# Setup of a vision-tower kernel by groups of three tiles, with the load queues rearranged

### Which function is being tuned?

```python
# 8 images of 32 x 32 patches, 29 features; D = 128
h = x @ W + position_table                      # tokens
h = concat([cls_tok, h])                        # 1025 tokens
n = layernorm(h)
# first attention: 8 heads of 64, values of 128 a head
q, k, v = n @ Wq, n @ Wk, n @ Wv
scores = q @ k.T / sqrt(64)                     # a score that is 0 becomes -1e9
o = softmax(scores) @ v
h = h + layernorm(o @ Wo + bo + n) * gamma + beta
# expert lookup: 8 heads, 64 keys on 2 sides, top 16 of 16 x 16, gelu, two embedding tables
h = h + lookup(layernorm(h), W_q, keys, down_embed, up_embed)
# second attention: one head of 128; the row with the smallest row sum of image 0 is zeroed
h = h + attention(layernorm(h), kernel)
# routed attention: a small router on the mean token picks one of 3 sets of weights
h = h + routed(layernorm(h), r_w1, r_b1, r_w2, r_b2, wq, wk, wv, wo)
```

### What does the change do?

The position table moves from SyncE's queue to ScalarE's, ahead of the weights for values and output, which are issued behind the first patch copies. SyncE loads the first image, then the query and key weights, then the peer image into a place of its own. The image is loaded by groups of three tiles with three neighbouring rows of x in each partition, and the copy out of PSUM puts the tokens back in order. Tokens, statistics, normalisation and transposes go group by group; the Newton steps of the inverse root are still one for all nine tiles. The identity matrix is built by VectorE. The first jobs are reordered (two of the weight products, the query, three keys, two weight products), each with a staging place of its own; the query's moves stay on SyncE's queue, and the keys' twelve moves become four, each three chunks long, on ScalarE's. The peer's tokens and the residual with the bias come behind the first keys. The loads of the later stages, before issued in the setup, are issued two groups at a time behind the stream's own moves.

```diff
 
 def lookahead_jobs():
 
-    jobs = [(-1, 0, "k", 0, c) for c in range(NC)] + [(-1, 0, "q", 0, 0)] + [(-1, 0, "m", 0, c) for c in range(4)]
+    jobs = [(-1, 0, "m", 0, c) for c in range(2)] + [(-1, 0, "q", 0, 0)] + [(-1, 0, "k", 0, c) for c in range(NC)]
+    jobs += [(-1, 0, "m", 0, c) for c in range(2, 4)]
     for s in range(STREAM + LAST_SLOTS):
...
 FIRST_JOBS = sum(job[0] < 0 for job in JOBS)
+FIRST_BANKS = (6, 7, 6, 7, 0, 1, 6, 7)
+FIRST_PAIRS = 1 + NC
+LOOKUP_LOADS = {n: tuple(range(2 * n, 2 * n + 2)) for n in range((8 + SINGLES) // 2 + 1)}
...
     n = pairs_before(i)
-    return 16 * sum(moves_of(k) for k in range(i + 1) if is_pair(JOBS[k]) and (n - pairs_before(k)) % STAGED == 0)
+    return 16 * sum(moves_of(k) for k in range(FIRST_JOBS, i + 1)
+                    if is_pair(JOBS[k]) and (n - pairs_before(k)) % STAGED == 0)
+
+
+def staged_at(i):
+
+    return pairs_before(i) % FIRST_PAIRS if i < FIRST_JOBS else (pairs_before(i) - FIRST_PAIRS) % STAGED
...
         else:
-            banks_.append(i)
+            banks_.append(FIRST_BANKS[i])
...
+        pt_at = nc.lookup_mloc(pt_whole).addr
+        first_high = nc.alloc_sbuf_tensor_at("first_high", [128, FIRST_PAIRS, CH], FR, offset=pt_at)
+        first_rest = nc.alloc_sbuf_tensor_at("first_rest", [128, FIRST_PAIRS, CH], FR, offset=pt_at + 4 * FIRST_PAIRS * CH)
...
+        xin_peer = wexp[:, 0, :, :].rearrange("p t c -> p (t c)")[:, 0:NT * F].rearrange("p (t f) -> p t f", f=F)
...
-            sp.dma_start(base[:], pe.rearrange("(t p) d -> p t d", p=T)).then_inc(cls_loaded, 16)
             sp.dma_start(w_tok[:], W).then_inc(tok_w_loaded, 16)
             xs = x.rearrange("b h w f -> b (h w) f")
 
-            def load_image(b):
-
-                xb = xs[b, :, :]
-                sp.dma_start(xin[1:T, 0, :], xb[0:T - 1, :]).then_inc(x_loaded, 16)
-                sp.dma_start(xin[:, 1:NT - 1, :], xb[T - 1:T * (NT - 1) - 1, :]
-                             .rearrange("(t p) f -> p t f", p=T)).then_inc(x_loaded, 16)
-                sp.dma_start(xin[0:LAST, NT - 1, :], xb[T * (NT - 1) - 1:SEQ - 1, :]).then_inc(x_loaded, 16)
+            def load_image(b, dst):
+
+                rows = xs[b, :, :]
+                for c in range(NC):
+                    def part(p, end, j, j_end):
+
+                        first = CH * c + 3 * p + j - 1
+                        count = (end - p) * (j_end - j)
+                        sp.dma_start(dst[p:end, 3 * c + j:3 * c + j_end, :].rearrange("p j f -> p (j f)"),
+                                     rows[first:first + count, :].rearrange("(p j) f -> p (j f)", j=j_end - j)
+                                     ).then_inc(x_loaded[b][c], 16)
+
+                    part(int(c == 0), T - int(c == NC - 1), 0, 3)
+                    if c == 0:
+                        part(0, 1, 1, 3)
+                    if c == NC - 1:
+                        part(T - 1, T, 0, 2)
 
             sp.wait_ge(xin_zero, 1)
-            load_image(0)
-            sp.wait_ge(cls_loaded, 16)
-            sp.dma_start(base[0:1, 0, :], cls_tok[0, :, :]).then_inc(cls_loaded, 16)
-
-            def load(dst, src):
-
-                NLOAD[0] += 16
-                sp.dma_start(dst, src).then_inc(loaded, 16)
-
-            load(w_k0[:], Wk)
-            load(w_q0[:], Wq)
-
-            sp.wait_ge(xT_ps, 1)
-            load_image(1)
+            load_image(0, xin)
+            sp.dma_start(w_q0[:], Wq).then_inc(qk_loaded, 16)
+            sp.dma_start(w_k0[:], Wk).then_inc(qk_loaded, 16)
+            load_image(1, xin_peer)
 
             def load_late(dst, src):
 
                 NLATE[0] += 16
                 sp.dma_start(dst, src).then_inc(late_loaded, 16)
 
-            for s in range(2):
-                load_late(look_q.rearrange("p (h s d) -> p h s d", h=NE_HEADS, s=2)[:, :, s, :],
-                     W_q[:, s * 512:(s + 1) * 512].rearrange("m (h d) -> m h d", h=NE_HEADS))
-            load_late(stage[0:NKEYS, 0:1024].rearrange("k (h c) -> k h c", h=NE_HEADS),
-                 keys.rearrange("h k s d -> k h (s d)"))
-            for dst, src in ((stage[:, 1024:1152], down), (w_up, up)):
-                for i in range(SINGLES):
-                    load_late(dst[START[i]:START[i] + RUN[i], :], src[TOPK * i:TOPK * i + RUN[i], :])
-                rest = slice(TOPK * SINGLES, TOPK * TOPK)
-                load_late(dst[START[SINGLES]:NCAND, :], src[rest, :].rearrange("(i k) d -> i k d", k=TOPK)[:, 0, :])
-            for t, v in ((gamma_t, gamma), (beta_t, beta)):
-                load_late(t[:], bass.AP(v.tensor, 0, [[0, T], [1, D]]))
-            load_late(w_a1[:], qkv.rearrange("c d o -> d c o"))
-            load_late(rw1[:], r_w1)
-            load_late(rb1[:], r_b1.rearrange("(n a) -> n a", a=1))
-            load_late(rw2[:], r_w2)
-            load_late(rb2[:], r_b2.rearrange("(a n) -> a n", a=1))
+            def load_lookup(n):
+
+                if n < 2:
+                    load_late(look_q.rearrange("p (h s d) -> p h s d", h=NE_HEADS, s=2)[:, :, n, :],
+                              W_q[:, n * 512:(n + 1) * 512].rearrange("m (h d) -> m h d", h=NE_HEADS))
+                elif n == 2:
+                    load_late(stage[0:NKEYS, 0:1024].rearrange("k (h c) -> k h c", h=NE_HEADS),
+                              keys.rearrange("h k s d -> k h (s d)"))
+                elif n < 3 + SINGLES:
+                    i = n - 3
+                    for to, src in ((stage[:, 1024:1152], down), (w_up, up)):
+                        load_late(to[START[i]:START[i] + RUN[i], :], src[TOPK * i:TOPK * i + RUN[i], :])
+                elif n == 3 + SINGLES:
+                    rest = slice(TOPK * SINGLES, TOPK * TOPK)
+                    for to, src in ((stage[:, 1024:1152], down), (w_up, up)):
+                        load_late(to[START[SINGLES]:NCAND, :],
+                                  src[rest, :].rearrange("(i k) d -> i k d", k=TOPK)[:, 0, :])
+                elif n == 4 + SINGLES:
+                    for t, v in ((gamma_t, gamma), (beta_t, beta)):
+                        load_late(t[:], bass.AP(v.tensor, 0, [[0, T], [1, D]]))
+                elif n == 5 + SINGLES:
+                    load_late(w_a1[:], qkv.rearrange("c d o -> d c o"))
+                elif n == 6 + SINGLES:
+                    load_late(rw1[:], r_w1)
+                    load_late(rb1[:], r_b1.rearrange("(n a) -> n a", a=1))
+                elif n == 7 + SINGLES:
+                    load_late(rw2[:], r_w2)
+                    load_late(rb2[:], r_b2.rearrange("(a n) -> a n", a=1))
 
             low, high = slice(0, K0), slice(K0, 2 * K0)
 
             def move(i, dst, src, from_rows):
 
-                n = pairs_before(i) % STAGED
+                n = staged_at(i)
                 sp.dma_start(dst.bitcast(FP32), src[from_rows, n, :].bitcast(FP32)).then_inc(moved[n], 16)
 
             def move_keys(i, pair, c):
@@ -712,13 +741,25 @@
                         move(i, q_high[half, 2 * (pair % 2) + j, :], pair_high, rows)
                         move(i, q_rest[half, 2 * (pair % 2) + j, :], pair_rest, rows)
 
+            sp.wait_ge(rest_done, 1)
+            for j, rows in enumerate((low, high)):
+                for half in (low, high):
+                    for dst, src in ((q_high, first_high), (q_rest, first_rest)):
+                        sp.dma_start(dst[half, j, :].bitcast(FP32),
+                                     src[rows, 0, :].bitcast(FP32)).then_inc(first_q_moved, 16)
             for i, (_, _, kind, pair, c) in enumerate(JOBS):
+                if i < FIRST_JOBS:
+                    continue
                 if kind in "kq":
                     sp.wait_ge(rest_done, pairs_before(i) + 1)
                 if kind == "k":
                     move_keys(i, pair, c)
                 if kind == "q":
                     move_queries(i, pair)
+                if kind in "kq":
+                    for n in LOOKUP_LOADS.get(pairs_before(i) - FIRST_PAIRS, ()):
+                        load_lookup(n)
+            assert NLATE[0] == 16 * (3 + 2 * (SINGLES + 1) + 7)
 
             def load_routes():
...
 
         @block.gpsimd
         def _(pool):
-            nc.gpsimd.memset(xin[:], 0.0).then_inc(xin_zero, 1)
+            nc.gpsimd.memset(xin[:], 0.0)
+            nc.gpsimd.memset(xin_peer, 0.0).then_inc(xin_zero, 1)
...
             nc.gpsimd.memset(first_token[:], 0.0)
             nc.gpsimd.memset(ones1[:], 1.0).then_inc(pool_setup, 1)
             pool.wait_ge(pool_setup, 1)
-            nc.gpsimd.affine_select(out=ident[:], in_=ident[:], compare_op=ALU.not_equal, fill=1.0,
-                                    base=0, pattern=[[-1, 128]], channel_multiplier=1)
...
                 return nc.scalar.activation(dst, src, ACT.Copy)
 
-            def normed_T(k, dst, first):
-
-                act.wait_ge(xnT_ps[k], 1)
-                copy(dst[:].rearrange("p (c w) -> p c w", c=NC), banks(first, 3, D, CH)).then_inc(xnT_ready[k], 1)
```

(240 more changed lines are left out.)

### What did one profiled run look like?

One profiled execution on the slowest core, in us unless ns is written; L12 is line 12 of the kernel. 1 busy time (PEld: TensorE's weight loads), 2 busy tenths in 40 slices (PEclk: granted clock), 3 DMA queues, 4 the chain that ended last, 5 costly groups with the idle time before them and its releaser, 6 DMA issues. The chain is left out here.

```text
span 1071.1 us, 16958 instructions; the slowest of 8 cores (1067.9 to 1071.1 us)
## 1 busy us (share of the span) xinstructions
PE 900.1 (84%) x5130; PEld 672.3 (63%) x5130; DVE 826.9 (77%) x3404; ACT 680.0 (63%) x1114; POOL 202.2 (19%) x296
## 2 busy tenths in 40 slices
PE   2699999999989998999989898984667267998996
PEld 2578888887768877776767676642446234555554
DVE  0466556778998999998999899878995569777751
ACT  0288878899879888888788786832223141454553
POOL 0000000003323312423342332423562000000000
PEclk9999999999989999999989999996778578899997
DMA  4342111111222221100111011000000100000000
GB/s 113 86 93 66 41 28 42 29 35 27 49 59 67 66 54 24 31 15 20 26 32 26 22 24 27 1 1 1 1 1 9 22 1 0 1 2 1 1 8 14
DMA packets 40696, 31.21 MB, mean 29 GB/s; under 512 B 16579, under 2 KB 40222, under 8 KB 40606
## 3 DMA queue, kind: packets, MB, share of 16 engines
q1 hardware_dynamic: 39302, 29.02, 12.0%
q10 hardware_dynamic: 1304, 1.11, 0.4%
HBM read 4.36 MB, written 0.52 MB: 5 GB/s over the span
## 5 line engine op out<-in xcount | busy, mean ns | idle before, releaser
L1767 PE MATMUL ps<-pt_whole,v_all 128*128 128x342 f32 x768 | 252.4, 462 | 0.0
L1022 ACT ACTIVATE rings<-rings,rowmax 114x1025 f32<-114x1025 f32 x144 | 167.2, 1161 | 34.0 <-DVE rowmax L1422 33.9
L1422 DVE CUSTOM_DVE_ANT_0 rings<-rings 114x1025 f32<-114x1025 f32 x144 | 183.2, 1272 | 5.0
L879 ACT ACTIVATE rings<-ps 114x1026 f32<-114x1026 f32 (+1 forms) x146 | 150.6, 1031 | 56.4 <-PE ps L1767 32.5
L1767 PEld LDWEIGHTS ps<-pt_whole,v_all 128*128 128x128 f32 x768 | 144.5, 196 | 57.5 <-issue 4.8
L879 ACT ACTIVATE pt_whole<-ps 128x912 f32<-128x912 f32 x144 | 134.7, 935 | 30.8 <-PE ps L2065 30.4
L2065 PEld LDWEIGHTS ps<-ident,rings 114*128 114x128 f32 x1152 | 125.2, 141 | 43.2 <-ACT rings L1022 6.7
L2065 PE MATMUL ps<-ident,rings 114*128 114x114 f32 x1152 | 137.2, 262 | 4.3 <-ACT pt_whole L879 4.2
L1129 ACT ACTIVATE big<-ps 114x684 f32<-114x684 f32 (+1 forms) x108 | 75.0, 739 | 89.7 <-PE ps L1767 89.2
L1419 DVE TENSOR_SCALAR rings<-rings 114x1025 f32<-114x1025 f32 x144 | 103.4, 718 | 31.8 <-ACT rings L879 20.2
L1767 PE MATMUL ps<-k_all,q_high 128*114 128x342 f32 x432 | 112.8, 370 | 6.3 <-DMA q_rest<-pair_rest 5.9
(11 more groups left out here) (284 smaller groups left out, 1520.7 us busy)
## 6 DMA issues: line engine op xcount, KB each, us to landing
q_high<-pair_high SPq DMA_DIRECT2D x96, 85.5 KB, 2.1
q_rest<-pair_rest SPq DMA_DIRECT2D x96, 85.5 KB, 2.2
k_all<-pair_high SPq DMA_DIRECT2D x48, 85.5 KB, 2.1
k_all<-pair_rest SPq DMA_DIRECT2D x48, 85.5 KB, 2.2
base<-in_position_table SPq DMA_DIRECT2D x1, 513.0 KB
w_vo<-in_L_attn_Wv ACTq DMA_DIRECT2D x1, 512.0 KB
w_o<-in_L_attn_Wo ACTq DMA_DIRECT2D x1, 512.0 KB
routes<-in_L_ffn_W_q SPq DMA_DIRECT2D x2, 256.0 KB
```

The source lines that it names most:

```text
L879: return nc.scalar.activation(dst, src, ACT.Copy)
L1022: nc.scalar.activation(mrow(u), mrow(u), ACT.Exp, bias=rowmax[:, u % UNITS:u % UNITS + 1], scale=-1.0, accum_out=rowsum[:, u % UNITS:u % U ...
L1422: nc.vector.tensor_tensor_reduce(out=mrow(s), in0=ring[:, s % 2, 0:SEQ], in1=mrow(s), scale=-1.0 / math.sqrt(K0), scalar=3.0e38, op0=ALU.a ...
L1767: return nc.tensor.matmul(out_, lhsT, rhs, start=start, stop=stop)
```

### How long did it take before?

| what | value |
|---|---|
| time, median of 3 runs | 1073.44 us (1072.93 to 1074.91) |
| time of the profiled execution | 1072.91 us |
| its span on the slowest core | 1071.1 us |
| spans of the 8 cores | 1067.9 to 1071.1 us |
| TensorE matmuls | 900.1 us busy, 84% |
| VectorE | 826.9 us busy, 77% |
| ScalarE | 680.0 us busy, 63% |
| window 0 to 60 us: TensorE, VectorE, ScalarE | 30.1, 16.0, 11.1 us busy |
| window 80 to 150 us: TensorE | 70.0 of 70 us busy |
| moves of 85.5 KB, issue to landing | 2.1 to 2.2 us |

### Did it help?

The kernel now needs 0.56% less time.

The changed kernel takes 1067.94 us, the kernel before 1073.44 us (medians of 5 runs each). The ratio is 0.9944, with an interval of 0.9928 to 0.9961: faster by 0.56%, 5.5 us by the medians, where 19.7 us had been forecast. Some executions fall in a slower state of the chip (two of the changed kernel's five, 1088.83 and 1126.62 us), so each ratio compares the other, fast runs alone, while the medians count every run. The profiled execution took 1066.73 us, with a span of 1064.9 us on the slowest core, against 1072.91 and 1071.1 us before.

A forecast was written before the change was run, and what follows sets the result against it. The prediction took a serial chain, not an engine, to bound the kernel up to the first scores, with TensorE nearly always busy behind. Sum: 1073.4 - 21.5 (earlier first scores) + 1.8 (slot 6 wait) = 1053.7 us, range 1048 to 1060.

The forecast's parts named there:

- A serial chain bounds the start, and a shorter setup passes to the end as a shift: Up to the first scores (53.41 us before) no engine binds; TensorE is nearly always busy behind, so setup gains pass on.
- with the table off SyncE's queue the image arrives by 5 to 6 us, and the tokens start near 8 us: Setup's loads: image held up behind the position table; table by 8 us, tokens near 8 instead of 24.7, 16.7 us off.
- From the tokens to the first move 12.7 us, from there to the first scores 11: Later setup: 14.4 us becomes 12.7 by three-tile groups, 1.7 off; 14.3 becomes 11 by reordered moves, 3.3 off.
- two terms: First move to first scores: keys' remainders ready 3.5 us later, then some 2 us of issue.
- three savings: Setup up to the first scores: 16.7 us before the tokens, 1.7 to the first move, 3.3 to the first scores.
- The lookup loads add 1.8 us of wait at slot 6: Slot 6, 0.58 us wait before: loads add 4.5 us ahead of its moves, SyncE's gaps absorb 2.7, leaving 1.8.
- The way to the slower side: Setup and stream: both queues back up, only 4 to 5 us won, 11.5 us of lookup issues become waits: 1080 us; slower 0.03.

### Why was the prediction wrong: the direction held, the size did not?

The kernel became faster, as forecast, but by 5.5 us (1073.44 to 1067.94 us) and not by 19.7. The main cause of the small gain is two costs of about 6 us each; the forecast had no term for the first and priced the second at 1.8 us. Pieces of the image and of the position table with 113 rows arrived slowly and kept the tokens from starting before 17.94 us (with those pieces cut into 112 rows and one row the kernel took 1061.94 us). And the lookup loads (weights and tables of a later stage), issued ahead of the moves of slot 6, the first slot that needs the second pair of heads, stopped the stream of attention slots (with them issued behind those moves it took 1061.68 us). With both undone it took 1057.03 us, 3.3 us above the forecast of 1053.7.

- **A serial chain bounds the start, and a shorter setup passes to the end as a shift: right.** What was left at slot 7 was still there at slot 60 (6.82 and 6.83 us on core 0), and the span of that core is 7.3 us shorter.
- **The failed step: with the table off SyncE's queue the image arrives by 5 to 6 us, and the tokens start near 8 us.** They started at 17.94 us. The forecast read a long image issue behind the table as queueing behind it, took the queue change to cure it, and had no term for the shape of a piece. The first and the last group of the image and the first piece of the table have 113 rows. The five image issues still took 9.54 us, while from 9 to 12 us the transfer engines were only 9% busy and moved 23 GB/s. The kernel before had 113-row pieces of the image too, one tile long; whether they held its image was not tested. With 112 rows and one row the seven issues took 2.41 us, the first group was transposed at 4.65 us instead of 11.23, and the tokens started at 12.06 us. With only the image cut, the tokens waited for the table until 14.45 us (one run). The Trainium skill, "DMA: Bandwidth & Descriptors", section "Why a DMA increments its semaphore by 16 and not by 1", states the rule: a transfer runs on the largest number of engines up to 16 that divides the outermost dimension of its source and its destination. By that rule 113, a prime, gets one engine and 112 gets 16; the trace agrees, with 0.07 to 0.08 of 16 engines busy from 9 to 11 us, a little over one, while both queues moved 22 to 24 packets a microsecond. For the rest of the table, 114 rows, the rule gives 6 engines, by estimate a share of 0.375; the trace shows 0.35 from 3 to 6 us.
- **What stays of that step is open.** The tokens were 9.9 us late; cutting the 113-row pieces brought back 5.9 us of that (12.06 us), and together with the later lookup loads 4.5 us in the execution that was traced (13.47 us). The transfer engines are nearly full from 6 to 9 us then (a share of 0.97 in that trace), but from 10 to 13 us, with the tokens still waiting for the table, their share is 0.26; no run isolates what holds the table and the last image group. The 5.5 us from 8 to 13.47 us are what the forecast is still short at the first scores (37.4 us against 32), and about 2 of them are made up by a slot 6 that waits 0.30 us, where the forecast had priced 1.8 us more than the 0.58 of before.
- **From the tokens to the first move 12.7 us, from there to the first scores 11: nearly right.** They took 12.6 (17.94 to 30.53) and 11.9 us (30.53 to 42.39), against 14.4 and 14.3 before. So the first stretch gained 1.8 us where 1.7 was priced, and the second 2.5 us where 3.3 was. Inside the second two terms missed in opposite directions: the key moves could be issued 1.7 us after the first query move and not 3.5, but their issue took 3.8 us (32.26 to 36.06) and not 2. That the two nearly cancel is luck. (The forecast's three savings add up to 21.7 us; its sum took 21.5.) A wait of TensorE of 4.29 us for the output weights, not in the sum, was mostly hidden behind the normalisation; it fell to 1.44 us with the cut pieces. Why it fell was not isolated.
- **The lookup loads add 1.8 us of wait at slot 6: mechanism right, size wrong.** The forecast put 4.5 us of lookup issues ahead of slot 6's moves and let gaps of SyncE take up 2.7 of them. The issues do add up to 4.6 us (1.30 + 0.70 + 0.61 + 0.42 + 0.71 + 3 x 0.29). But the gaps took up only 1.9: SyncE's stretch of issues grew by 2.7 us (17.7 instead of 15.0), while the slots ahead of it ran 0.6 us quicker, so slot 6 waited 3.69 us instead of 0.58. And the forecast had no term for the clock: behind that wait TensorE's clock was granted at 0.71 and 0.63 for 5 us, between its levels of 2.4 and 1.2 GHz, and slot 6 became another 1.67 us longer. Together 4.8 us. With the loads issued behind slot 6's moves, the slot waited 0.30 us, the clock stayed at 1.00, and nothing was given back.
- **The way to the slower side** (new loads backing up in both queues, tokens at 24.7 us, all lookup issues turned into waits, 1080 us) did not come, but both its halves were there in part: one queue did back up, and the loads did turn into a wait. That should have pulled the range up.

### What carries over to other kernels?

Before a load is moved to another queue, look at its shape: if its outermost dimension is a count such as 113, cut it into a multiple of 16 and a remainder (here 112 and 1: one more small piece at each place, and 6 us less). And read the transfer engines' busy share while the kernel waits: a long wait at a share of 0.09, as here, is no lack of bandwidth. Loads that nobody needs yet still take issue time in a queue; put them behind the moves of the first slot that has no slack, not just behind the first move. And price a TensorE wait of some microseconds at more than its length, as the matmuls behind it may run at a lower clock (here 3.35 us instead of 1.89 for six of them, behind a wait of 3.69 us).

### What did the runs show of the hardware that was not expected?

- With 113-row pieces in both queues, each moved 22 to 24 packets a microsecond from 9 to 11 us, 18 to 21 GB/s on the whole core. By that rate 113 rows take about 5 us, an estimate, though the piece holds only 38.4 KB; the query and key weights, 256 KB each in 128 rows, landed in 3.2 and 5.2 us in the same execution.
- The issuing engine can be held too: one image issue by SyncE took 5.15 us in the changed kernel, against 0.38 us at most with the pieces cut. It is not so behind every such piece: ScalarE's two issues behind the table's 113-row piece took 0.77 and 0.31 us.
- A 3.69 us wait of TensorE in full stream was followed by 5 us at a mean granted clock of 0.66; a wait of 0.30 us at the same slot was followed by 1.00. With the 113-row pieces cut, a wait of 2.76 us there was followed by 0.50 from 60 to 65 us: the shorter wait was no cheaper behind it (six value matmuls in 3.62 us, against 3.35 behind 3.69 us and 1.89 behind 0.30 us).
